# A recurrent scan with all its elementwise work on VectorE instead of shared between VectorE and GpSimd

### What does this kernel compute?

```python
def step(carry, tok):
    slots, St = carry
    q = tok @ sb_wq + sb_bq
    a = jax.nn.softmax(jnp.einsum('bd,bnd->bn', q, slots) / scale, -1)
    read = jnp.einsum('bn,bnd->bd', a, slots)
    slot_out = read @ sb_wo + sb_bo
    wr = tok @ sb_ww + sb_bw
    g = jax.nn.sigmoid(a)[..., None]
    slots = (1 - g) * slots + g * (a[..., None] * wr[:, None, :])
    xh = tok @ p_win + p_bin
    ...
    bindings = jnp.einsum('bn,bnd->bd', ba, slots)
    xh = xh + bindings @ bp_w + bp_b
    for l in range(2):
        ...
        Sk = jnp.einsum('bhij,bhj->bhi', Sl, kh)
        Sl = Sl + (beta[..., None] * (vh - Sk))[..., None] * kh[:, :, None, :]
        o = jnp.einsum('bhij,bhj->bhi', Sl, qh).reshape(-1, H)
        xh = _ln(xh + o @ dn_wo[l] + dn_bo[l], dn_lng[l], dn_lnb[l])
        St = St.at[l].set(Sl)
    supd = ba[..., None] * xh[:, None, :] @ sup_w + sup_b
    g2 = jax.nn.sigmoid(ba)[..., None]
    slots = (1 - g2) * slots + g2 * supd
    out = slot_out + xh @ op_w + op_b
    return ((slots, St), out)
```

### What does the change do?

GpSimd does no work in the step any more. VectorE does the whole bind product, the read product, both write terms, the slot update and both memory updates. The query product and its sum, which were cut in three pieces each, become one operation each. The write terms are added to the slots one after the other instead of to each other first. The semaphores between the two engines are gone.

```diff
--- before.py
+++ after.py
@@ -1106,7 +1106,7 @@
     V = Z.SD // J
     M = N + 2
     LOADS = 2 + Z.L * (8 * J + 4) + 2 * J
-    PER = 60
+    PER = 66
     RB = N * 7 // 16
     R1, R2 = N // 4, N * 5 // 8
     STEPS = T + 1
@@ -1235,38 +1235,6 @@
                 pool.wait_ge(S["consts_ready"], 3)
                 for l in range(Z.L):
                     pool.memset(mem[l][:, :, :], 0.0).then_inc(S["consts_ready"], 1)
-                pool.sem_inc(S["mem_ready"], Z.L)
-                pool.sem_inc(S["slots_ready"], 1)
-                with pool.Fori(0, STEPS // 2) as i:
-                    step.enter(i, 2 * (Z.L + 3))
-                    for n in range(2):
-                        t = i * 2 + n
-                        wide = lambda ap: ap[:, 0:N].unsqueeze(2).to_broadcast([P, N, V])
-
-                        def update_memory(l):
-                            pool.wait_ge(S["dv_ready"], t * 2 + l + 1)
-                            step(pool.tensor_tensor(outer_m[:, :, :], dv[l][:, :].unsqueeze(2).to_broadcast([P, DH, DH]),
-                                                    kn[l][:, :].unsqueeze(1).to_broadcast([P, DH, DH]), ALU.mult))
-                            pool.tensor_tensor(mem[l][:, :, :], mem[l][:, :, :], outer_m[:, :, :], ALU.subtract).then_inc(S["mem_ready"], 1)
-                            pool.wait_ge(S["mem_ready"], t * 2 + l + 1 + Z.L)
-
-                        pool.wait_ge(S["w2_ready"], t + 1)
-                        pool.tensor_tensor(prod[:, 0:RB, :], slots[:, 0:RB, :], w2[:, 0:RB].unsqueeze(2).to_broadcast([P, RB, V]), ALU.mult).then_inc(S["bound"], 1)
-                        pool.wait_ge(S["bound"], t + 1)
-                        pool.wait_ge(S["ax_ready"], t + 1)
-                        pool.tensor_tensor(prod_r[:, :, :], slots[:, :, :], a[:, :].unsqueeze(2).to_broadcast([P, M, V]), ALU.mult).then_inc(S["prod_r_ready"], 1)
-                        pool.wait_ge(S["coef_ready"], t + 1)
-                        step(pool.tensor_tensor(write[:, :, :], in_wr[n].unsqueeze(1).to_broadcast([P, N, V]), wide(c1), ALU.mult))
-                        pool.tensor_tensor(write_u[:, :, :], slots[:, N + 1:M, :].to_broadcast([P, N, V]), wide(keep_last), ALU.mult).then_inc(S["outer_done"], 1)
-                        pool.wait_ge(S["outer_done"], t + 1)
-                        step(pool.tensor_tensor(write[:, :, :], write[:, :, :], write_u[:, :, :], ALU.add))
-                        update_memory(0)
-                        pool.wait_ge(S["queried"], t + 1)
-                        step(pool.tensor_tensor(slots[:, 0:N, :], slots[:, 0:N, :], wide(keep), ALU.mult))
-                        pool.tensor_tensor(slots[:, 0:N, :], slots[:, 0:N, :], write[:, :, :], ALU.add).then_inc(S["slots_ready"], 1)
-                        pool.wait_ge(S["slots_ready"], t + 2)
-                        update_memory(1)
-                    step.leave(STEPS // 2)
 
             @block.tensor
             def _(pe):
@@ -1401,10 +1369,8 @@
                         dve.wait_ge(S["w2_ready"], t + 1)
                         step.tick(dve.tensor_tensor_reduce(junk[:, :], w2[:, 0:N], delta[:, :], 1.0, 0.0, ALU.mult, ALU.add, w2[:, N:N + 1]))
                         step(dve.tensor_tensor_reduce(junk2[:, :], w2[:, 0:N], last[:, :], 1.0, 0.0, ALU.mult, ALU.add, w2[:, N + 1:M]))
-                        dve.wait_ge(S["slots_ready"], t + 1)
-                        step.tick(dve.tensor_tensor(prod[:, RB:M, :], slots[:, RB:M, :], w2[:, RB:M].unsqueeze(2).to_broadcast([P, M - RB, V]), ALU.mult))
+                        step.tick(dve.tensor_tensor(prod[:, :, :], slots[:, :, :], spread(w2, M), ALU.mult))
                         step(dve.tensor_tensor_reduce(junk[:, :], gab[:, 0:N], col(n, Z.BA), 1.0, 0.0, ALU.mult, ALU.add, cwr[:, :]))
-                        dve.wait_ge(S["bound"], t + 1)
                         step(dve.tensor_reduce(bind[:, :], prod[:, :, :].rearrange("p n d -> p d n"), X, ALU.add))
                         step(dve.scalar_tensor_tensor(out=bind[:, :], in0=in_wr[n], scalar=cwr[:, :], in1=bind[:, :], op0=ALU.mult, op1=ALU.add))
                         dve.tensor_tensor(bind_wide[:, :, :], bind[:, :].unsqueeze(1).to_broadcast([P, J, V]),
@@ -1418,16 +1384,16 @@
                         step(dve.tensor_copy(last[:, :], col(n, Z.C2)))
                         step.tick(dve.tensor_tensor(delta[:, :], delta[:, :], col(n, Z.G2), ALU.add))
                         dve.wait_ge(loaded[m], i * 80 + 80 + 80 * n)
-                        step.tick(query(in_q[m], 0, R1))
+                        dve.tensor_tensor(prod_r[:, :, :], slots[:, :, :], spread(a, M), ALU.mult).then_inc(S["prod_r_ready"], 1)
                         dve.wait_ge(S["xh_in_psum"], t + 1)
                         dve.tensor_tensor(xh[:, :], C_[:, 0:H], col(n, Z.XH, H), ALU.add).then_inc(S["xh_ready"], 1)
                         dve.wait_ge(S["xh_ready"], t * 3 + 1)
                         for l in range(Z.L):
                             step.tick(dve.tensor_tensor(xhb[:, :], xh[:, :], bo[:, l, :], ALU.add))
                             if l == 0:
-                                step.tick(query(in_q[m], R1, R2))
+                                step.tick(query(in_q[m], 0, M))
                             else:
-                                step.tick(summed(R1, R2))
+                                step.tick(dve.tensor_tensor(slots[:, 0:N, :], slots[:, 0:N, :], spread(keep), ALU.mult))
                             dve.wait_ge(S["qkv_in_psum"], t * 2 + l + 1)
                             dve.tensor_copy(qkv[:, :], E_[:, 0:3 * DH + 1]).then_inc(S["qkv_ready"], 1)
                             dve.wait_ge(S["qkv_ready"], t * 2 + l + 1)
@@ -1435,7 +1401,6 @@
 
                             step.tick(dve.tensor_tensor_reduce(junk[:, 0:DH], k, k, 1.0, 1e-19, ALU.mult, ALU.add, ssq[:, :]))
                             dve.tensor_tensor_reduce(junk2[:, 0:DH], k, q, 1.0, 0.0, ALU.mult, ALU.add, kq[:, :]).then_inc(S["ssq_ready"], 1)
-                            dve.wait_ge(S["mem_ready"], t * 2 + l + 1)
                             step.tick(dve.tensor_tensor(mprod[:, :, :, :], mem[l][:, :, :].unsqueeze(1).to_broadcast([P, 2, DH, DH]),
                                                         qkv[:, 0:2 * DH].rearrange("p (s j) -> p s j", s=2).unsqueeze(2).to_broadcast([P, 2, DH, DH]), ALU.mult))
                             dve.wait_ge(S["eb_ready"], t * 2 + l + 1)
@@ -1455,16 +1420,23 @@
                             step(dve.scalar_tensor_tensor(out=no[:, :], in0=dv[l][:, :], scalar=rkq[:, :], in1=msum[:, 0, :], op0=ALU.mult, op1=ALU.subtract))
                             dve.tensor_tensor(no_wide[:, :, :], no[:, :].unsqueeze(1).to_broadcast([P, J, DH]),
                                               part_of[:, :].unsqueeze(2).to_broadcast([P, J, DH]), ALU.mult).then_inc(S["no_ready"], 1)
+                            step.tick(dve.tensor_tensor(outer_m[:, :, :], dv[l][:, :].unsqueeze(2).to_broadcast([P, DH, DH]),
+                                                        kn[l][:, :].unsqueeze(1).to_broadcast([P, DH, DH]), ALU.mult))
                             if l == 0:
-                                query(in_q[m], R2, M).then_inc(S["queried"], 1)
-                                step.tick(summed(0, R1))
+                                step.tick(dve.tensor_tensor(write[:, :, :], in_wr[n].unsqueeze(1).to_broadcast([P, N, V]), spread(c1), ALU.mult))
+                                step.tick(dve.tensor_tensor_reduce(junk[:, 0:V], in_wr[n], in_q[m], 1.0, 0.0, ALU.mult, ALU.add, part[:, M:M + 1]))
+                                step.settle()
+                                summed(0, M).then_inc(S["part_ready"], 1)
                             else:
-                                step.tick(dve.tensor_tensor_reduce(junk[:, 0:V], in_wr[n], in_q[m], 1.0, 0.0, ALU.mult, ALU.add, part[:, M:M + 1]))
-                                dve.wait_ge(S["queried"], t + 1)
-                                summed(R2, M).then_inc(S["part_ready"], 1)
+                                step.tick(dve.tensor_tensor(write_u[:, :, :], slots[:, N + 1:M, :].to_broadcast([P, N, V]), spread(keep_last), ALU.mult))
                                 dve.wait_ge(S["read_in_psum"], t + 1)
                                 dve.wait_ge(stored[n], i * 32 + 32)
                                 dve.tensor_reduce(out_r[n][:, :], R_[:, :].rearrange("p (n d) -> p d n", d=V), X, ALU.add).then_inc(S["read_ready"], 1)
+                                step.settle()
+                                step(dve.tensor_tensor(slots[:, 0:N, :], slots[:, 0:N, :], write[:, :, :], ALU.add))
+                            step.tick(dve.tensor_tensor(mem[l][:, :, :], mem[l][:, :, :], outer_m[:, :, :], ALU.subtract))
+                            if l == 1:
+                                step.tick(dve.tensor_tensor(slots[:, 0:N, :], slots[:, 0:N, :], write_u[:, :, :], ALU.add))
```

(1 more changed line is left out.)

### What did one profiled run look like?

One profiled execution on the slowest core, in us unless ns is written; L12 is line 12 of the kernel. 1 busy time (PEld: TensorE's weight loads), 2 busy tenths in 40 slices (PEclk: granted clock), 3 DMA queues, 4 the chain that ended last, 5 costly groups with the idle time before them and its releaser, 6 DMA issues. The chain is left out here.

```text
span 10041.0 us, 75753 instructions
## 1 busy us (share of the span) xinstructions
PE 3587.3 (36%) x15350; PEld 2181.8 (22%) x15351; DVE 7545.8 (75%) x15915; ACT 1161.2 (12%) x4517; POOL 4282.8 (43%) x2003
## 2 busy tenths in 40 slices
PE   7612961322222222222222222222222222365382
PEld 4402740111111111111111111111111111244261
DVE  3452543599999999999999999999999999644211
ACT  2201320000000000000000000000000000143020
POOL 0034025255555555555555555555555555300202
PEclk8856985555555555555555555555555555576696
DMA  3012221100000000000000000000000000000141
GB/s 119 21 51 71 77 76 47 37 4 4 4 4 4 4 4 4 4 4 4 4 4 4 4 4 4 4 4 4 4 4 4 4 4 4 16 2 1 52 134 57
DMA packets 352620, 218.39 MB, mean 22 GB/s; under 512 B 104274, under 2 KB 331907, under 8 KB 352579
## 3 DMA queue, kind: packets, MB, share of 16 engines
q1 hardware_dynamic: 336195, 184.38, 6.5%
q0 software_dynamic: 16384, 33.59, 1.1%
HBM read 131.85 MB, written 85.97 MB: 22 GB/s over the span
## 5 line engine op out<-in xcount | busy, mean ns | idle before, releaser
L1304 PE MATMUL banks<-scan_prod_r,ident 128*128 128x512 f32 x1024 | 960.3, 1093 | 0.0
L1259 POOL TENSOR_TENSOR scan_write<-scan_in_part,scan_c 128x2048 f32<-128x2048 f32 x128 | 467.4, 3652 | 813.6 <-DVE scan_keep_last L1415 813.6
L1292 PE MATMUL banks<-scan_same_b,scan_bind_wide 128*128 128x128 f32 x256 | 101.8, 501 | 1889.0 <-DVE scan_bind_wide L1410 1889.0
L1254 POOL TENSOR_TENSOR scan_prod<-scan_slots,scan_w 128x896 f32<-128x896 f32 x128 | 219.3, 1713 | 1171.0 <-DVE scan_w L1400 1171.0
L1262 POOL TENSOR_TENSOR scan_write<-scan_write,scan_write_u 128x2048 f32<-128x2048 f32 x128 | 668.6, 5224 | 10.0
L1405 DVE TENSOR_TENSOR scan_prod<-scan_slots,scan_w 128x1216 f32<-128x1216 f32 x128 | 637.5, 4980 | 4.4
L1285 PE MATMUL banks<-ident,scan_xh 32*64 32x32 f32 x512 | 106.5, 299 | 1461.6 <-DVE scan_xh L1482 1046.4
L1482 DVE SCALAR_TENSOR_TENSOR scan_xh<-scan_xhb,scan_rstd,scan_ln_b 128x64 f32<-128x64 f32 x128 | 580.7, 4537 | 4.5
L1266 POOL TENSOR_TENSOR scan_slots<-scan_slots,scan_write 128x2048 f32<-128x2048 f32 x128 | 575.1, 4493 | 10.0
L1436 DVE CUSTOM_DVE_ANT_0 scan_junk<-scan_qkv 128x16 f32<-128x16 f32 x256 | 563.8, 2202 | 8.8
L1248 POOL TENSOR_TENSOR scan_outer_m<-scan_dv,scan_kn 128x256 f32<-128x256 f32 x256 | 158.2, 618 | 879.7 <-DVE scan_dv L1453 879.7
(11 more groups left out here) (485 smaller groups left out, 11096.0 us busy)
## 6 DMA issues: line engine op xcount, KB each, us to landing
experts_w<-in_L_ffn_w_dram SPq DMA_DIRECT2D x128, 256.0 KB, 2.8
scan_in_rep<-record SPq DMA_DIRECT2D x516, 40.0 KB, 1.7
experts_x<-dispatched SPq DMA_DIRECT2D x288, 64.0 KB, 1.8
results<-experts_y SPq DMA_DIRECT2D x288, 64.0 KB, 1.6
dispatched<-attn_zeros SPq DMA_DIRECT2D x1, 16384.0 KB, 59.9
dispatched<-attn_zeros SPq DMA_DIRECT2D x1, 8192.0 KB, 88.1
experts_xe<-dispatched SPq DMA_DIRECT2D x64, 128.0 KB, 2.6
results<-experts_y SPq DMA_DIRECT2D x64, 128.0 KB, 1.8
```

The lines of the kernel that those rows point to most:

```text
L1259: step(pool.tensor_tensor(write[:, :, :], in_wr[n].unsqueeze(1).to_broadcast([P, N, V]), wide(c1), ALU.mult))
L1304: pe.matmul(R_[:, :], core.ident[:, :], prod_r[:, 16 * k:16 * k + 16, :].rearrange("p n d -> p (n d)"), start=k == 0, stop=False)
```

### How fast was the old version?

| | before |
|---|---|
| time, median of 2 runs | 10027.65 us (10024.49 to 10030.81) |
| span of the profiled execution | 10041.0 us |
| VectorE (DVE) busy | 7545.8 us, 75% |
| GpSimd (POOL) busy | 4282.8 us, 43% |
| TensorE (PE) busy | 3587.3 us, 36% |
| ScalarE (ACT) busy | 1161.2 us, 12% |
| one scan step, from one step's query sum to the next (steady state) | 52.75 us |
| in the 52.75 us from 5000.00 on: DVE, POOL, PE, ACT busy | 49.88, 29.35, 15.43, 4.03 us |
| granted TensorE clock there | 0.53 |

### Did it help?

Run time went down by 10.9%.

The kernel takes 8936.85 us (median of 2 runs, 8934.61 to 8939.1) against 10027.65 us before. The ratio is 0.8914, with a 95% interval of 0.8888 to 0.894: the kernel is 10.9% faster, by 1,091 us.

The account below looks back on a forecast made before the run. The prediction took VectorE to bound the scan step, much of its time being GpSimd's holds. Per step 24.2 us go, 15.7 and 0.5 come: 8.0 us, times 128 1,020 us, from 10,028 to about 9,010 us (8,910 to 9,130).

Parts of the forecast that it names:

- The holds: VectorE's operations beside GpSimd's in a scan step: their lengths less those unaccompanied, 24.2 us a step, would go.
- The new passes: Work VectorE takes over in the scan step, less 0.6 us saved by merging queries and sums: adds 15.7 us a step.
- The reciprocal deviation: In layer 0, VectorE's wait for this value, which GpSimd's hold used to hide, adds 0.5 us a step.
- The bind sum: VectorE's sum in the scan step keeps its 3.67 us, because GpSimd is idle there.
- The sum: Net gain per scan step: 24.2 - 15.7 - 0.5 = 8.0 us, or 1,020 us over 128 steps.
- The way to no gain: VectorE's broadcast or in-place passes take 3.67 us for 2112 elements, not 2.35: 9.1 us more a step, about 10,170 us.

### Why was the prediction right?

The forecast was 9,010 us (8,910 to 9,130) and the time 8,937 us. The main cause of the gain is that GpSimd's operations had been holding VectorE, the engine that bounds the scan, for longer than VectorE needs for the same work. In the kernel before, GpSimd's product of 2048 elements lasted 3.65 us, and VectorE's 64-element addition beside it 3.54 us instead of 0.22; the same work on VectorE is a pass of 2.28 us. In the new kernel, with three products of GpSimd on tiles of its own in each step, which nothing waits for, the time rose to 10,504 us, and three small operations of VectorE lasted 4.2 to 4.4 us instead of 0.2. With every hand-over kept but GpSimd's operations cut to one row, which leaves most of that work out, the step fell from 52.91 to 30.15 us, and with a single product given back to GpSimd in the new kernel the step rose by 1.11 us, which is 3.32 lost less 2.20 saved.

- **The holds, put at 24.2 us a step.** The forecast took the lengths of VectorE's operations beside GpSimd's less their lengths alone. Against the lengths measured once GpSimd's work was gone or short, the same difference is 24.1 us. With GpSimd's operations cut short the step fell by 22.8 us, with 0.9 us of waits left uncovered and small GpSimd operations still there. The term held.
- **The new passes, put at 15.7 us.** Their lengths were right: 2.28 us for 2048 elements, 2.35 for 2112, 0.42 for 256. Adding lengths was not quite: a pass starts about 0.08 us before the one ahead has ended. Ten added passes are 0.8 us too much by that; merging three queries and three sums saved less than the 0.6 us forecast for the same reason, by some 0.3 us. So the passes cost some 15.2 us, 0.5 us a step or 60 us in all less than forecast. This is the largest part of the 73 us between forecast and time.
- **The reciprocal deviation, put at 0.5 us.** The forecast added this for a wait of layer norm 0 on ScalarE that GpSimd's hold had hidden. The wait is there and measures 0.25 us, 32 us less in all. No other answer of TensorE or ScalarE became a new wait.
- **The bind sum, kept at 3.67 us.** It measures 3,675 ns in both kernels. GpSimd was idle beside it before, so its length is its own.
- **The sum, put at 8.0 us a step.** With the three measured terms it is 24.1 less 15.2 less 0.25, or 8.6 us, and 8.55 was measured.
- **The way to no gain,** passes with a broadcast operand or in place that run at the bind sum's rate of 3.67 us for 2112 elements (10,170 us), did not happen: the write product with its broadcast operands and the addition in place took 2.28 us for 2048 elements, and the query product 2.35 us for 2112.

The page "SBUF — State Buffer" of the Trainium skill, section "SBUF: two separate sides", states that VectorE and GpSimd share one pair of ports under an exclusive lock, which the first to start keeps for the whole instruction, and that a VectorE operation with two inputs in SBUF (the memory on the core that holds the tiles) contends only with a GpSimd operation that reads SBUF. The traces agree: VectorE's additions ended within 0.1 us of GpSimd's product, while memsets of GpSimd left a two-input pass beside them at 2.35 us. The page "GPSIMD Engine Reference" of the Trainium skill, section "Elementwise — side-by-side cycle accounting", gives 4,497 ns on GpSimd for a two-input addition of 2048 fp32 elements against 2,293 ns on VectorE. Here the GpSimd products of two full tiles took 4.5 us when nothing held them, and VectorE's passes of 2048 elements 2.28 us; products with a broadcast operand took GpSimd 3.65 us.

### What carries over to other kernels?

When a tiny operation on the bounding engine lasts microseconds and ends together with an operation of GpSimd, work "given" to GpSimd is being paid for by VectorE at GpSimd's slower rate (here 3.65 us against 2.28 for a product of 2048 elements). In this kernel moving it back cost VectorE less than it was already losing. Whether it does in another one depends on how much of VectorE's work beside it is held: the sums and statistics, which read one tile, kept their lengths. Compare the loss (the length of the small operation beside GpSimd less its length alone) with the length of VectorE's own pass; here 3.32 us against 2.20. Busy time hides this, since a held operation counts as busy: VectorE read 49.9 busy us a step of which some 24 were holds.

### What did the runs show of the hardware that was not expected?

- In a run where GpSimd filled tiles of its own with zeros, its memset, which reads nothing, left VectorE's two-input operations alone but held a `tensor_scalar` of 16 f32 elements from SBUF to SBUF: 1.48 us instead of 0.23, until the memset beside it had ended. The page "VectorE: DVE Perf Modes" of the Trainium skill, section "What auto-detection actually checks", states that a single-source operation with source and destination in SBUF can take the mode 2×_2P, which would fit; that this mode was what held it here was not tested.
- Where GpSimd did three back-to-back products on tiles of its own in each step, two wide passes of VectorE slipped in between them, and GpSimd's product behind each then read 6.6 us instead of 4.5. The two engines took turns one instruction at a time, so a chain of three GpSimd products did not keep VectorE out for all three.
- The bind sum, which reads with a stride of 32 elements, takes 3,675 ns for 2112 elements, where a sum over neighbouring elements takes 2,353 ns for the same number. The two also differ in the number of sums that they make, 32 against 66, and no run told the stride from that.
